# Cross attention: scores in three products of split keys and queries, and softmax by pairs of heads

## The edit

The keys are kept as a high part (ScalarE's copy out of the bank, rounded to fp32r) and a low part (VectorE takes the bank plus the bias minus the high part); so are the queries. A score is the sum of three fp32r products. The softmax of the two pairs of a group, with its transposes, is issued pair by pair instead of for both at once: the transposes of pair 0 stand before the third block of keys, those of pair 1 behind it. attend waits for all the transposed probabilities before it starts.

```diff
# allocation
-            m.kT = sb("keysT", [P, TP])
+            m.khi = sb("keysT_hi", [P, TP], F32R)
+            m.klo = sb("keysT_lo", [P, TP], F32R)
-            m.qblk = sb("queries_blk", [P, NG, P])
+            m.qblk = [sb(f"queries_blk_{x}", [P, NG, P], F32R) for x in ("hi", "lo")]
...
# TensorE
-            def score(b, g, c, j):
+            def score(b, g, c, j, n):
-                r = slice(j * 2 * DH, (j + 1) * 2 * DH)
-                return pe.matmul(PB[:, S_BANK + 2 * j + c % 2, 0:TQ], m.qblk[r, g, :], m.kT[r, c * TQ:(c + 1) * TQ],
-                                 start=True, stop=True)
+                r, t = slice(j * 2 * DH, (j + 1) * 2 * DH), slice(c * TQ, (c + 1) * TQ)
+                q, k = ((0, m.khi), (0, m.klo), (1, m.khi))[n]
+                return pe.matmul(PB[:, S_BANK + 2 * j + c % 2, 0:TQ], m.qblk[q][r, g, :], k[r, t],
+                                 start=(n == 0), stop=(n == 2))
...
                 for c in range(2):
-                    for j in range(2):
-                        last = score(b, g, c, j)
+                    for n in range(3):
+                        for j in range(2):
+                            last = score(b, g, c, j, n)
...
                     attend(b, g - 1)
+                    probsT(b, g, 0)
                     keys(b, k + 2)
-                    probsT(b, g)
+                    probsT(b, g, 1)
                     keys(b, k + 3)
...
# ScalarE
                     magnitudes(b, g, 2)
                     magnitudes(b, g, 3)
+                    exp(b, g, 0)
                     keys(b, k + 1)
-                    exps(b, g)
+                    exp(b, g, 1)
                     outputs(b, g - 1)
+                    probsT(b, g, 0)
                     keys(b, k + 2)
-                    probsT(b, g)
+                    probsT(b, g, 1)
...
# VectorE
                 for h in range(4):
                     r = slice(h * DH, (h + 1) * DH)
-                    ins = dve.tensor_copy(m.qblk[r, :, h % 2 * S:(h % 2 + 1) * S], m.qT[r, :, bass.ds(b * S, S)])
+                    ins = dve.tensor_copy(m.qblk[0][r, :, h % 2 * S:(h % 2 + 1) * S], m.qT[r, :, bass.ds(b * S, S)])
+                ins.then_inc(s["q_hi"], 1)
+                dve.wait_ge(s["q_hi"], b + 1)
+                for h in range(4):
+                    r, n = slice(h * DH, (h + 1) * DH), slice(h % 2 * S, (h % 2 + 1) * S)
+                    ins = dve.tensor_tensor(m.qblk[1][r, :, n], m.qT[r, :, bass.ds(b * S, S)],
+                                            m.qblk[0][r, :, n].bitcast(F32), ALU.subtract)
                 ins.then_inc(s["q_blk"], 1)
+            def key_split(b, *ks):
+                for k in ks:
+                    u, (g, c) = K_AT[k], divmod(k % 16, 4)
+                    dve.wait_ge(s["k_hi"], b * 16 + (k + 1))
+                    t = slice(c * TQ, (c + 1) * TQ)
+                    dve.scalar_tensor_tensor(m.klo[:, t], PB[:, u % KV_RING, 0:TQ], m.bqkv[:, 1, g:g + 1],
+                                             m.khi[:, t].bitcast(F32), ALU.add, ALU.subtract).then_inc(s["k_out"], 1)
...
             def batch(b, prev, more):
                 for g in range(NG):
                     G = b * NG + g
+                    k, keyed = 4 * g + 4, g < 3 or more
...
                     scores(b, g, "a")
                     if g == 3 and more:
                         split_ctx(b + 1, 2)
+                    if keyed:
+                        key_split(b, k)
                     scores(b, g, 2)
-                    scores(b, g, 3)
-                    negmax(b, g)
+                    for j in range(2):
+                        scores(b, g, 3, (j,))
+                        negmax(b, g, j)
+                    normalise(b, g, 0)
+                    if keyed:
+                        key_split(b, k + 1)
+                    normalise(b, g, 1)
                     if g == 2 and more:
                         split_ctx(b + 1, 0)
                     if g == 3 and more:
                         split_ctx(b + 1, 3)
-                    normalise(b, g)
-                    if g < 3 or more:
-                        probsT(b, g)
+                    probsT(b, g, 0)
+                    if g and keyed:
+                        key_split(b, k + 2)
+                    if keyed:
+                        probsT(b, g, 1)
+                    if g == 0:
+                        key_split(b, k + 2)
                     if g == 2 and more:
                         split_ctx(b + 1, 1)
+                    if keyed:
+                        key_split(b, k + 3)
                 if more:
                     queries(b + 1)
```

More of the change, by code:

```diff
@@ L184, in build @@
         NPC = len(PIECES)
+        HALF = 8
         TLAST = T - 3 * TQ
@@ L225, in cross_alloc @@
                 "wq_in", "wk_in", "wv_in", "wo_in", "small_in", *(f"ctx_in{c}" for c in range(4)), "qblk_zero", "w_hi", "w_lo",
-                "ctx_hi", "ctx_lo", "q_full", "q_ready", "q_blk", "kv_full", "k_out", "v_out",
+                "ctx_hi", "ctx_lo", "q_full", "q_ready", "q_hi", "q_blk", "kv_full", "k_hi", "k_out", "v_out",
                 "score_full", "score_out", "score_abs", "max_neg", "exp_done", "recip_done", "probs_ready", "probsT_full",
@@ L285, in keys @@
                     act.wait_ge(s["kv_full"], b * NU_KV + (u + 5))
-                    act.activation(m.kT[:, c * TQ:(c + 1) * TQ], PB[:, u % KV_RING, 0:TQ], ACT.Identity,
-                                   bias=m.bqkv[:, 1, g:g + 1]).then_inc(s["k_out"], 1)
+                    act.activation(m.khi[:, c * TQ:(c + 1) * TQ], PB[:, u % KV_RING, 0:TQ], ACT.Identity,
+                                   bias=m.bqkv[:, 1, g:g + 1]).then_inc(s["k_hi"], 1)
             def values(b, *cs):
@@ L300, in magnitudes @@
                 if at == "a" and (not isinstance(b, int) or G):
-                    act.wait_ge(s["probsT_full"], G * NPC)
+                    act.wait_ge(s["probsT_full"], G * 4)
                 for j in range(2):
@@ L311, in magnitudes, with exp, probsT @@
                     act.activation(dst, src, ACT.Abs).then_inc(s["score_abs"], 1)
-            def exps(b, g):
+            def exp(b, g, j):
                 G = b * NG + g
                 if not m.biased:
-                    act.wait_ge(s["score_abs"], G * 6 + 6)
-                act.wait_ge(s["max_neg"], G + 1)
-                for j in range(2):
-                    act.activation(m.p[:, j, 0:T], m.p[:, j, 0:T], ACT.Exp, bias=m.nm[:, j:j + 1],
-                                   accum_out=m.sum[:, j:j + 1]).then_inc(s["exp_done"], 1)
-            def probsT(b, g):
-                G = b * NG + g
[L325 to L329, removed]
+                    act.wait_ge(s["score_abs"], G * 6 + (5 + j))
+                act.wait_ge(s["max_neg"], G * 2 + (j + 1))
+                act.activation(m.p[:, j, 0:T], m.p[:, j, 0:T], ACT.Exp, bias=m.nm[:, j:j + 1],
+                               accum_out=m.sum[:, j:j + 1]).then_inc(s["exp_done"], 1)
+            def probsT(b, g, j):
+                G = b * NG + g
+                act.wait_ge(s["probsT_full"], G * 4 + (2 * j + 1))
+                act.activation(m.pT[:, 0:HALF, j * P:(j + 1) * P].rearrange("p (z c) n -> p z c n", z=2),
+                               PB[:, S_BANK:S_BANK + 2, :].rearrange("p z (c n) -> p z c n", c=4), ACT.Copy)\
+                   .then_inc(s["probsT_out_act"], 1)
             def outputs(b, g):
@@ L358, in batch @@
                 magnitudes(b, 0, 3)
+                exp(b, 0, 0)
                 keys(b, 5)
-                exps(b, 0)
+                exp(b, 0, 1)
                 if prev:
                     outputs(b, -1)
-                values(b, 0, 1)
-                probsT(b, 0)
+                values(b, 0)
+                probsT(b, 0, 0)
+                values(b, 1)
+                probsT(b, 0, 1)
                 values(b, *range(2, TC))
@@ L390, in batch @@
                 magnitudes(b, 3, 3)
+                exp(b, 3, 0)
                 if more:
                     keys(b, 17)
-                exps(b, 3)
+                exp(b, 3, 1)
                 outputs(b, 2)
+                probsT(b, 3, 0)
                 if more:
                     keys(b, 18)
-                probsT(b, 3)
+                probsT(b, 3, 1)
                 if more:
@@ L482, in scores_a @@
                     pe.wait_ge(s["probsT_out_act"], 2 * G)
-                    pe.wait_ge(s["probsT_out_dve"], 2 * G)
+                    pe.wait_ge(s["probsT_out_dve"], 4 * G)
                 pe.wait_ge(s["k_out"], b * 16 + (4 * g + 2))
                 for c in range(2):
-                    for j in range(2):
-                        last = score(b, g, c, j)
-                        if c == 1:
-                            last.then_inc(s["score_full"], 1)
+                    for n in range(3):
+                        for j in range(2):
+                            last = score(b, g, c, j, n)
+                            if c == 1 and n == 2:
```

(93 more changed lines are left out.)

## What the kernel has to compute

```python
x = x + _L0_xattn_ref(_layernorm(x), ctx_1024, ctx_1024, ...)      # A
...
x = x + _L1_xattn_ref(_layernorm(x), ctx_1024, fside_SxS2_0, ...)  # D

def _L0_xattn_ref(q, k, v, Wq, bq, Wk, bk, Wv, bv, Wo, bo):
    # 16 heads of 32
    def proj(x, W, b):
        y = x @ W.T + b
        return y.reshape(B, -1, HEADS, D_K).transpose(0, 2, 1, 3)
    qh, kh, vh = (proj(q, Wq, bq), proj(k, Wk, bk), proj(v, Wv, bv))
    scores = jnp.abs(jnp.einsum('bhsd,bhtd->bhst', qh, kh) / math.sqrt(D_K))
    attn = jax.nn.softmax(scores, axis=-1)
    out = jnp.einsum('bhst,bhtd->bhsd', attn, vh)
    return out.transpose(0, 2, 1, 3).reshape(B, S, D_MODEL) @ Wo.T + bo
```

## The kernel as it stood

| | before |
|---|---|
| median time of 3 runs | 3436.59 us (3435.16 to 3439.66) |
| profiled execution, its own time | 3434.17 us |
| its span in the trace | 3432.4 us |
| TensorE matmul busy | 3075.5 us (90%) |
| VectorE busy | 1476.3 us (43%) |
| ScalarE busy | 1393.8 us (41%) |
| share of PE in the chain of waits | 73% |
| granted TensorE clock, mean | 0.977 of full |

### Its profile

How to read it: one execution, slowest core, us unless ns; L and a number is a source line. 1 busy time by engine, 2 the same in 40 slices (tenths; PEclk the granted TensorE clock), 3 DMA queues, 4 the chain that set the end, 5 groups by cost and what they waited for, 6 DMA issues and landing times.

```text
span 3432.4 us, 49298 instructions
## 1 busy us (share of the span) xinstructions
PE 3075.5 (90%) x19957; PEld 2304.0 (67%) x19957; DVE 1476.3 (43%) x2157; ACT 1393.8 (41%) x2007; POOL 197.9 (6%) x98
## 2 busy tenths in 40 slices
PE   8999999999977979999999999875577899999997
PEld 5777777777754747777777777431133678888886
DVE  3432343234265533234323442579946443333333
ACT  3554565446443133344433443243315334333432
POOL 1000000000000000000000000036620000000000
PEclk9999999999988989999999999999999999999999
DMA  3100111010022030011101100200020222222220
GB/s 130 40 29 12 40 40 39 2 40 14 1 94 70 31 127 30 11 40 40 40 1 40 40 13 1 80 25 0 0 101 17 74 85 88 97 98 98 98 98 12
DMA packets 46319, 165.97 MB, mean 48 GB/s; under 512 B 7944, under 2 KB 8456, under 8 KB 39600
## 3 DMA queue, kind: packets, MB, share of 16 engines
q1 hardware_dynamic: 46128, 163.06, 13.4%
HBM read 160.95 MB, written 2.10 MB: 48 GB/s over the span
## 4 chain that ended last, share of the span: by engine, by line
PE 73%; DVE 12%; ACT 9%; issue 3%; DMA 1%; DVEq 0%; SPq 0%; ACTq 0%; POOL 0%
PE banks L466 17%; PE banks L455 13%; PE banks L1976 11%; PE banks L1991 10%; PE banks L474 5%; PE banks L510 5%; DVE banks L1629 4%; ACT D_probs L319 2%; ACT A_probs L319 2%; PE banks L836 2%; DVE E_weighed L1636 2%; PE banks L1110 1%; ACT D_probs L328 1%; ACT A_probs L328 1%; PE banks L413 1%
## 5 line engine op out<-in xcount | busy, mean ns | idle before, releaser
L638 DVE TENSOR_REDUCE A_maxima<-A_probs 128x1 f32<-128x804 f32 (+2 forms) x192 | 124.0, 702 | 417.4 <-ACT A_probs L311 417.4
L636 DVE CUSTOM_DVE_ANT_0 D_probs<-banks,D_score_bias 128x804 f32<-128x804 f32 (+2 forms) x192 | 126.9, 711 | 390.4 <-PE banks L474 388.0
L1834 ACT ACTIVATE F_hidden<-banks,F_b 128x512 f32<-128x512 f32 x128 | 88.0, 688 | 424.2 <-PE banks L1976 424.2
L2144 DVE TENSOR_TENSOR F_hidden_lo<-F_hidden,F_hidden_hi 128x512 fp32r<-128x512 f32 x128 | 88.3, 690 | 394.1 <-ACT F_hidden_hi L1840 394.1
L1547 PE MATMUL banks<-E_weighed,ident 128*128 128x512 f32 x256 | 135.3, 654 | 103.5 <-DVE E_weighed L1636 103.2
L1976 PE MATMUL banks<-F_tok_T_hi,F_w_hi 128*128 128x512 f32 x512 | 203.4, 397 | 0.0
L1976 PE MATMUL banks<-F_tok_T_hi,F_w_lo 128*128 128x512 f32 x512 | 203.0, 396 | 0.0
L1976 PE MATMUL banks<-F_tok_T_lo,F_w_hi 128*128 128x512 f32 x512 | 203.0, 396 | 0.0
L1991 PE MATMUL banks<-F_w_hi,F_hidden_lo 128*128 128x512 f32 x512 | 200.6, 392 | 0.0
L1991 PE MATMUL banks<-F_w_hi,F_hidden_hi 128*128 128x512 f32 x512 | 199.9, 390 | 0.0
L1991 PE MATMUL banks<-F_w_lo,F_hidden_hi 128*128 128x512 f32 x512 | 199.2, 389 | 0.0
(11 more groups left out here) (356 smaller groups left out, 6639.0 us busy)
## 6 DMA issues: line engine op xcount, KB each, us to landing
F_raw<-in_F_w_dram SPq DMA_DIRECT2D x64, 1024.0 KB, 6.0
A_ctx_raw<-in_ctx_dram SPq DMA_DIRECT2D x32, 804.0 KB, 4.3
D_ctx_raw<-in_ctx_dram SPq DMA_DIRECT2D x32, 804.0 KB, 4.4
C_w_raw<-in_C_w_qkv_dram SPq DMA_DIRECT2D x4, 1536.0 KB, 7.0
F_w_in<-in_F_w_in_dram SPq DMA_DIRECT2D x1, 3072.0 KB, 10.2
C_w_o<-in_C_w_o_dram SPq DMA_DIRECT2D x1, 2048.0 KB, 11.0
E_w_in_x<-in_E_w_in_dram SPq DMA_DIRECT2D x1, 2048.0 KB, 8.3
E_w_in_gate<-in_E_w_in_dram SPq DMA_DIRECT2D x1, 2048.0 KB, 11.6
```

The source lines that it names most:

```text
L636: ins = dve.tensor_tensor_reduce(dst, src, side, 1.0, NEG, ALU.add, ALU.max, mx)
L638: ins = dve.tensor_reduce(mx, m.p[:, j, t0:t0 + n], AX.X, ALU.max)
L2144: dve.tensor_tensor(m.hl[:, c % 2, :], m.hid[:, c % 2, :], m.hh[:, c % 2, :].bitcast(F32), ALU.subtract)\
```

## On the chip

New time over old: 1.0057, so slower.

| | before | after |
|---|---|---|
| median time | 3435.88 us (4 runs, 3433.15 to 3439.66) | 3455.67 us (4 runs, 3453.04 to 3459.03) |
| ratio to before | | 1.0057, 95% interval 1.004 to 1.0075 |
| profiled execution, own time / span | 3434.17 / 3432.4 us | 3455.95 / 3454.2 us |
| TensorE busy | 3075.5 us | 3055.6 us |
| VectorE busy | 1476.3 us | 1671.1 us |

The change makes the kernel 19.8 us slower. TensorE is busy for less time than before and the span is longer all the same, so the loss is in its waits; the lower granted clock hides in the busy time, which would otherwise have shrunk more.

What follows compares the result with a forecast made beforehand. The prediction took TensorE's work and waits to set the time in the two cross attentions. Its terms, -46 + 5 - 3 + 35, came to about -9 us, thus 3428 us, range 3388 to 3472.

Steps and rivals of the forecast that it cites:

- Between batches: At 14 batch boundaries, scores start 2.5 us later behind VectorE's last key split, query copies and four subtractions: +35 us.
- Scores, -46 us: Cross attentions' scores: three one-pass products replace four passes, 0.3 to 0.45 us off each of 128 half blocks: -46 us.
- the strongest way to a slower kernel: In scores, the two pairs' one-pass products overlap less well, each needing its own weight load; half the gain, about 3451 us.
- Transposes, +5 us: TensorE's wait for VectorE's normalisation before the transposes stays, with up to 0.2 us more each time: about +5 us.
- The endings: At the ends of the layers, some 3 us come back.

Runs made afterwards that it cites:

- both moves: Changed kernel with queries prepared before the split of the last two key blocks and pair 0's transposes put behind the third key block: 3406.19 us.

## Looking back

### Why the prediction was wrong

The forecast was 9 us faster, and the kernel became 19.8 us slower (3435.88 to 3455.67 us).

**The main cause.** VectorE runs in order. At the end of a batch it now has to split the last block of keys before it may prepare the next batch's queries, and that preparation has grown by four subtractions; the next batch's scores wait for it. TensorE stands 4.45 us there, where it stood about 1.6 us at ten of the 14 boundaries of both layers and not at all at the other four, and works at half clock for some microseconds behind it. With only that preparation moved ahead of the last two splits the kernel took 3407.8 us, 47.9 us less; with only the four subtractions left out, 3427.7 us, 28.0 us less. Either brings it below the kernel before. Without the split of keys and queries, but with the order by pairs, it took 3398.8 us. Not all of the 4.45 us is this chain's: with the preparation moved ahead TensorE still stood 1.0 to 1.4 us at the loop's turns in layer A and 2.6 to 3.4 us in layer D, and without the split 2.5 to 4.5 us.

**The step that failed: "Between batches", +35 us.** The prediction took the extra wait at a boundary as the whole cost and left out the clock. The chain was named rightly. Its wait was somewhat undersized: 61.8 us in all where it had been 16.4, so 45 us more. The prediction had taken 2.5 us more at each of 14 boundaries from the one that it read; it was 2.8 us at ten of them, and over 4 us at the four that had had no wait (the subtractions took 1.71 us, not 1.3). And the term for the clock was missing. At full clock a half block of scores and the key block behind it take 3.7 us together; behind the 4.45 us wait they take 6.0 to 6.2 in layer D and 5.2 (once 5.7) in layer A, over 14 boundaries 28 us more. That alone turns the forecast round. The trace before had one row for it, which the prediction did not use: behind a wait of 1.99 us, the longest, the same two blocks took 5.5 us where they otherwise take 4.0.

**Scores, -46 us.** Mechanism right, size too large. The two pairs do run side by side in one-pass products as well. But a half block takes 1.31 us in place of 1.56, 0.25 us less, under the 0.3 to 0.45 us that were forecast. Six steps of 0.18 us leave 0.2 us for its two ends; eight such steps leave 0.1 us of the 1.56. Two steps of 0.18 were saved, and 0.1 us of it was lost at the ends. Eight half blocks in a batch, 128 in all, give 32 us at full clock. The Trainium skill, "TensorE: Matmul & The Clock Gate", section "Part 3: Packing small matmuls — row/col tiling", states that matmuls on different row groups of the array overlap, with the weight loads of one pulled ahead of the other's matmuls. The trace agrees: both products of a step together leave 0.35 us of busy time, as long as one of the keys' products. So what the prediction called the strongest way to a slower kernel, a poorer overlap of one-pass products, did not happen.

**Transposes, +5 us.** The wait for pair 0 did stay, but in layer A it grew to 2.03 and 2.73 us in the second and third of the three groups that wait, where it was 1.47 before. The waits themselves add 0.5 us to a batch there, 4 us in the layer. What was not foreseen is that the clock falls behind the longer ones: ten times in layer A, at 1.4 to 1.6 us each, 16 us. In layer D the clock never fell behind them, and the wait shrank by 1.4 us a batch, 11 us; that it is shorter there because no magnitudes are taken was not tested. So layer A alone pays: both layers have the wait between batches, but from its start to the start of what follows layer A takes 20.2 us more and layer D 0.7 us less. The endings gave back what was forecast, 2.6 us of 3: the last batch's first scores start 21.5 us later than before in layer A and 19.5 in layer D, the next layer's first rows 20.2 and 18.2.

**What the prediction did not see.** Transposes by pairs are quicker in themselves: 13 in 1.34 to 1.39 us and 26 in 2.7, against 3.2 for 26 before; about 1.8 us in each of 16 batches, 29 us. Why was not taken apart.

The terms so measured, in us: scores -32, transposes -29, keys at full clock (38.33 to 37.8 a batch) -8, values and attend +5, waits in the transposes +4 in A and -11 in D, the longer wait between batches +45, half clock behind it +28, half clock behind pair 0 in A +16, the one fall of before -2. Their sum is +16, of 19.8 measured: about +20 in layer A and -4 in layer D. They are means of the loop's batches taken for all; the first and last batches and the layers' ends are not resolved.

That the scores' gain is not worth its price even with the queries moved is also measured: 3407.8 us with the split and 3398.8 without it. The 32 us of the scores are eaten in good part by the waits for VectorE, with the splits in its queue: the waits in the transposes are 5.64 us a batch in layer A with the split and 4.28 without, 3.25 and 1.47 in layer D (25 us over 16 batches), and in the first seven batches of layer A the clock falls twelve times behind them with the split and never without it; the rest was not taken apart.

### What to carry to other kernels

Work that an engine prepares for the next stage belongs ahead of any wait for this stage's last result. When an off-path engine gets a new link between two others, walk its queue in order at the seams of the loop, not only in the steady state. And when a wait of TensorE grows, price it twice: the wait, and the half clock that may follow; here the second was 28 us to 45. One slow stretch in the trace before is a price, even if it stands there only once. And count the places of a wait in the trace rather than multiply the one that was read: here four of 14 were not like it.

Before a wait is called removable, ask what it covers: with the transposes of both pairs put side by side, the wait for the data became a wait for their banks of the same length.

### What the runs showed of the hardware

- TensorE's clock fell after waits of 4.45 us in every loop batch of the changed kernel, and after some, not all, of 2 to 3 us. After 2.03 us before pair 0 the 13 transposes took 2.68 us in one batch (at 357.13 us) and 1.40 in the next (473.90); after 2.71 us before the scores, without the low part of the queries, the first half block took its usual 1.30 us in one batch and 2.30 in the next, and with the order by pairs alone it took 2.43 us in place of 1.56 after 2.58. In the kernel before, one wait of 1.99 us did it; none of 1.84 us or less was seen to do it by itself. Two waits close together did: with both moves, 0.72 and 1.62 us with 8 transposes between them were followed by keys at a granted clock of 0.50 (240.0 to 243.3). So a kernel with waits of 2 to 3 us can have batches of different lengths: without the low part of the queries, layer A's batches took 112.2 and 116.4 us by turns.
- At a loop's turn TensorE waits even when the profile names no engine that it waits for: 1.8 to 2.0 us at three of the ten turns of the kernel before, 2.5 to 4.5 at all ten of the one with the order by pairs alone. At the other seven turns of the kernel before the wait is 1.5 to 1.6 us and is put down to ScalarE's copy of the last keys, which in the one at 380.84 us had ended 0.85 us before. In both kernels there is no wait at the first and the last batch boundary of a layer, which lie outside the loop. Why the length differs was not tried.
